# A graph layer on one core: the first panel's second product placed inside the second panel's first, with other orders of work at both ends

**Profiler page.** One profiled execution on the slowest core, in us unless ns is written; L12 is line 12 of the kernel. 1 busy time (PEld: TensorE's weight loads), 2 busy tenths in 40 slices (PEclk: granted clock), 3 DMA queues, 4 the chain that ended last, 5 costly groups with the idle time before them and its releaser, 6 DMA issues.

```text
span 398.1 us, 8138 instructions
## 1 busy us (share of the span) xinstructions
PE 370.6 (93%) x3660; PEld 141.3 (36%) x3660; DVE 269.7 (68%) x181; ACT 174.8 (44%) x245; POOL 104.8 (26%) x107
## 2 busy tenths in 40 slices
PE   0698996999999999999999999999999999999993
PEld 0434321333343333334333333433333343334463
DVE  4884999998927845892784589378458937840434
ACT  3323860644266064426606432660644266059031
POOL 1221580620160061016006102600610160063005
PEclk9999999999999999999999999999999999999998
DMA  6999999869929966992996699399669939500003
GB/s 177 381 387 387 382 333 334 303 227 390 386 88 393 387 245 236 389 387 84 393 386 243 236 384 386 99 390 387 234 238 389 387 94 381 206 2 2 3 0 132
DMA packets 57842, 108.15 MB, mean 272 GB/s; under 512 B 4048, under 2 KB 6608, under 8 KB 57808
## 3 DMA queue, kind: packets, MB, share of 16 engines
q1 hardware_dynamic: 55920, 107.55, 74.4%
q10 hardware_dynamic: 1888, 0.09, 0.3%
HBM read 106.32 MB, written 1.31 MB: 270 GB/s over the span
## 4 chain that ended last, share of the span: by engine, by line
PE 64%; DMA 13%; SPq 11%; issue 7%; POOL 4%; POOLq 0%
PE tT_ps L586 28%; PE h_ps L612 28%; DMA sets<-in_adj_dram 11%; SPq L235 10%; PE h_ps L597 8%; POOL rest_kept L309 2%; DMA rest<-in_adj_dram 2%; POOL x_sb L331 1%; SPq L231 1%; SPq L242 1%; POOLq L58 0%; POOL sets L319 0%; POOL sets L321 0%; POOL sets L317 0%; POOL sets L314 0%
## 5 line engine op out<-in xcount | busy, mean ns | idle before, releaser
L493 DVE STREAM_TRANSPOSE sets<-sets 128x2048 f32<-128x2048 f32 x80 | 177.6, 2277 | 28.2 <-PE tT_ps L586 28.2
L586 PE MATMUL tT_ps<-sets,e_sb 128*64 128x512 f32 x640 | 144.0, 599 | 1.7 <-DMA sets<-in_adj_dram 1.4
L309 POOL COPY rest_kept<-rest 32x1024 f32<-32x1024 f32 x80 | 82.7, 1034 | 227.2 <-PE h_ps L597 222.9
L612 PE MATMUL h_ps<-sets,t_rep 32*64 32x512 f32 x2304 | 125.9, 589 | 0.0
L366 ACT ACTIVATE rest_kept<-rest 32x1024 f32<-32x1024 f32 x80 | 84.4, 1054 | 24.6 <-PE h_ps L597 23.4
L500 DVE STREAM_TRANSPOSE rest_kept<-rest_kept 128x2048 f32<-128x2048 f32 x20 | 44.9, 2285 | 67.6 <-POOL rest_kept L309 52.2
L586 PEld LDWEIGHTS tT_ps<-sets,e_sb 128*64 128x64 f32 x640 | 44.4, 138 | 96.3 <-issue 85.6
L612 PEld LDWEIGHTS h_ps<-sets,t_rep 32*64 32x64 f32 x2304 | 50.3, 132 | 74.9 <-issue 74.9
L385 ACT ACTIVATE t_rep<-tT_sb 32x512 f32<-32x512 f32 x72 | 45.3, 629 | 47.2 <-PE h_ps L612 45.0
L373 ACT ACTIVATE tT_sb<-tT_ps 64x512 f32<-64x512 f32 x10 | 5.9, 594 | 95.8 <-PE tT_ps L586 95.8
L586 PE MATMUL tT_ps<-rest,e_sb 128*64 128x512 f32 x160 | 36.3, 593 | 3.3 <-DMA rest<-in_adj_dram 3.3
(11 more groups left out here) (51 smaller groups left out, 104.9 us busy)
## 6 DMA issues: line engine op xcount, KB each, us to landing
sets<-in_adj_dram SPq DMA_DIRECT2D x80, 1024.0 KB, 14.1
rest<-in_adj_dram SPq DMA_DIRECT2D x20, 1024.0 KB, 7.5
x_sb<-in_x_dram SPq DMA_DIRECT2D x5, 256.0 KB, 3.9
out_dram<-x_sb SPq DMA_DIRECT2D x10, 128.0 KB, 1.8
sets<-in_L_gnn_W_u_dram SPq DMA_DIRECT2D x2, 16.0 KB, 4.5
sets<-in_L_gnn_W_i_dram SPq DMA_DIRECT2D x2, 16.0 KB, 4.1
gamma_sb<-in_L_gnn_ln_gamma_dram ACTq DMA_DIRECT2D x1, 32.0 KB, 5.3
beta_sb<-in_L_gnn_ln_beta_dram ACTq DMA_DIRECT2D x1, 32.0 KB, 5.8
```

The lines of the kernel that those rows point to most:

```text
L309: pool.tensor_copy(dst, src).then_inc(moved_pool, 1)
L493: nc.vector.transpose(tile, tile).then_inc(turned, 1)
L586: last = nc.tensor.matmul(tT_ps[p % 2][half * D:(half + 1) * D, :], e_sb[:, g * RB + r, :], nat_rows(p, g)[:, r, :], start=(g == 0 and r < ...
L612: last = nc.tensor.matmul(h_ps[a][j * D:(j + 1) * D, :], reps(p)[part, q * SUB + b, :], set_rows(p, j)[part, :, column:column + Q], start= ...
```

**Starting point.**

| | us |
|---|---|
| median of 3 runs (lowest, highest) | 400.3 (400.07, 403.88) |
| the profiled execution's own time | 399.88 |
| its span in the profile | 398.1 |
| PE busy | 370.6 (93%) |
| DVE busy | 269.7 (68%) |
| ACT busy | 174.8 (44%) |
| POOL busy | 104.8 (26%) |
| granted TensorE clock, mean share of full speed | 0.995 |
| DMA, mean over the span | 272 GB/s |

**Computes.**

```python
h = jnp.maximum(_layernorm(x, axis=-1), 0.0)          # x: 5120 x 64
# in _L0_gnn_ref, with ego_embeddings = h and adj 5120 x 5120:
u = par_u[0] * par_u[1] * (diag_u[:, None] * ego_u @ W_u) + ego_u      # first 2048 rows
i = par_i[0] * par_i[1] * (diag_i[:, None] * ego_i @ W_i) + ego_i      # other 3072 rows
e = jnp.concatenate([u, i], axis=0)
h = adj @ (adj.T @ e)
mu = jnp.mean(h, axis=-1, keepdims=True)
var = jnp.var(h, axis=-1, keepdims=True)
out = (h - mu) * jax.lax.rsqrt(var + LN_EPS) * ln_gamma + ln_beta + res
# and the result is x + out
```

**Change tried.** The prologue's steps of the five units are interleaved on VectorE and ScalarE, and GpSimd's additions to x are put off behind its block moves of panels 0 and 1. The diagonals are loaded as rows and transposed by TensorE. TensorE runs 20 products of the identity with itself at first, whose results nobody reads. The rest of panel 0 gets a place of its own, in the buffer of the half panel (2, 0), and the loads and the waits on buffers follow. On TensorE, main0 and rest0 stand between the first five and the last five groups of t1. At the end each centring product of 128 rows becomes two of 64 rows, which share one 64 x 128 matrix pair; h is copied out of the banks in halves, the last `sum_rest` is split between the centring products, the last pair is added by VectorE, and its second group is stored by ScalarE's queue.

```diff
+        def rest_rows(p):
+
+            if p == 0:
+                return set_rows(2, 0)[:, SET - REST_RB:, :]
+            return rest[:, :, :]
...
-            if p < 2:
+            if p < 3:
...
-            return EGO[:, k * BANK:(k + 1) * BANK]
+            return rest_kept[:, k * BANK:(k + 1) * BANK]
...
+        def final_ps(k):
+            return two_ps[(3, 0, 1, 3, 0)[k]].rearrange("p j (r m d) -> p j r m d", m=2, d=D)
+
+        def final_rows(k, m):
+            return two_ps[(3, 0, 1, 3, 0)[k]].rearrange("p j (r m d) -> p (j r) m d", m=2, d=D)[:, :, m, :]
...
 
             load_x(0)
             load_x(1)
+            load_x(2)
+            natural(0, 0)
             sp.wait_ge(w_zeroed, 1)
...
                     sp.dma_start(w_blk[half * D:(half + 1) * D, s, half * D:(half + 1) * D], Wm[:, :]).then_inc(w_in, 16)
-            for u in range(2, PAIRS):
-                load_x(u)
+            natural(0, 1)
+            load_x(3)
+            natural(0, 2)
+            load_x(4)
+            natural(0, 3)
             def load_set(p, j):
                 n = 2 * p + j
                 if n == set_slot(2, 0):
                     sp.wait_ge(e_ready, PAIRS)
+                    sp.wait_ge(res_summed, PAIRS)
+                    sp.wait_ge(t_summed, t_count(0, REST[-1]))
+                    sp.wait_ge(moved_act, 1)
+                    sp.wait_ge(moved_pool, POOL_STEPS)
                 if n >= SETS:
                     sp.wait_ge(main_done, MAIN_TILES * ((n - SETS) // 2 + 1))
                 for k in range(SET_GROUPS):
                     natural(p, j * SET_GROUPS + k)
...
             def load_rest(p):
-                if p:
+                if p >= 2:
                     sp.wait_ge(t_summed, t_count(p - 1, REST[-1]))
...
-            for p in range(2):
-                load_set(p, 0)
-                load_set(p, 1)
-                load_rest(p)
-            for p in range(2, PANELS):
+            load_set(0, 1)
+            load_rest(0)
+            load_set(1, 0)
+            load_set(1, 1)
+            load_rest(1)
+            load_set(2, 0)
+            load_set(2, 1)
+            load_rest(2)
+            for p in range(3, PANELS):
...
             for k in range(PAIRS):
-                sp.wait_ge(out_ready, k + 1)
-                for g in BANKS[k]:
-                    dst = out[g * ROWS:(g + 1) * ROWS, :].rearrange("(p r) d -> p (r d)", p=P)
-                    src = x_sb[:, g * RB:(g + 1) * RB, :].rearrange("p r d -> p (r d)")
+                if k == PAIRS - 1:
+                    sp.wait_ge(last_ready, 1)
+                else:
+                    sp.wait_ge(out_ready, k + 1)
+                for g in BANKS[k][:1 if k == PAIRS - 1 else 2]:
+                    dst, src = stores(g)
                     sp.dma_start(dst, src).then_inc(stored, 16)
             sp.wait_ge(stored, 16 * 2 * PAIRS)
...
-            for u in range(PAIRS):
-                pool.wait_ge(ego_ready, u + 1)
...
+                else:
+                    pool.wait_ge(e_ready, PAIRS)
                 for s in POOL_MOVES:
...
+                if p == 0:
+                    pool.wait_ge(ego_ready, PAIRS)
+                    pool.wait_ge(moved_pool, moved)
+                    for u in range(PAIRS):
+                        pool.tensor_tensor(unit(x_sb, u), unit(x_sb, u), rows64(ego_rows(u)),
+                                           ALU.add).then_inc(res_summed, 1)
+                if p == 1:
+                    pool.wait_ge(affine_in, 16 * 2)
+                    pool.wait_ge(moved_pool, moved)
+                    for u in range(PAIRS):
+                        pool.tensor_tensor(unit(x_sb, u), unit(x_sb, u), per_column(beta_sb[:, :]),
+                                           ALU.add).then_inc(res_ready, 1)
...
+            pool.tensor_tensor(centring[:, 1, :], centring[:, 0, :], gamma_sb[:, :], ALU.mult).then_inc(c_ready, 1)
+
+            for k in range(PAIRS - 1):
+                rows = pair_rows(k)
...
+            for groups, diag, par in ((slice(0, USER_GROUPS), diag_u, par_u), (slice(USER_GROUPS, GROUPS), diag_i, par_i)):
+                count = groups.stop - groups.start
+                act.dma_start(diag_rows[groups, :], diag.rearrange("(g n) -> g n", g=count)).then_inc(diag_in, 16)
+                act.dma_start(par_sb[groups, :], par.rearrange("(o n) -> o n", o=1).to_broadcast([count, 2])).then_inc(diag_in, 16)
...
             squares(0)
-            for u in range(PAIRS):
-                root(u)
-                act.wait_ge(normed, u + 1)
-                nc.scalar.activation(unit(e_sb, u), rows64(ego_work(u % 2)), ACT.Relu).then_inc(ego_ready, 1)
-                if u + 1 < PAIRS:
-                    squares(u + 1)
-                egoT_copy(u)
-            for t, v in ((gamma_sb, gamma), (beta_sb, beta)):
-                act.dma_start(t[:, :], v.rearrange("(o n) -> o n", o=1).to_broadcast([P, D])).then_inc(affine_in, 16)
-            for p in range(PANELS):
-                if p == 0:
-                    move(0)
-                    take_odd(0)
-                    repeat_t(0)
-                elif p < LAST:
+            root(0)
+            squares(1)
+            relu(0)
+            root(1)
+            egoT_copy(0)
+            squares(2)
+            relu(1)
+            take_diag()
+            egoT_copy(1)
+            root(2)
+            squares(3)
+            relu(2)
+            egoT_copy(2)
+            root(3)
+            squares(4)
+            relu(3)
+            egoT_copy(3)
+            root(4)
+            relu(4)
+            egoT_copy(4)
+            move(0)
+            take_odd(0)
+            repeat_t(0)
+            for p in range(1, LAST):
+                if p > 1:
                     take_odd(p)
-                    move(p)
-                    repeat_t(p)
-                else:
-                    take_odd(LAST)
-                    repeat_t(LAST)
-                    move(LAST)
+                move(p)
+                if p == 1:
+                    take_odd(1)
+                    for t, v in ((gamma_sb, gamma), (beta_sb, beta)):
+                        act.dma_start(t[:, :], v.rearrange("(o n) -> o n", o=1).to_broadcast([P, D])).then_inc(affine_in, 16)
+                repeat_t(p)
+            take_odd(LAST)
+            repeat_t(LAST)
+            move(LAST)
...
             act.wait_ge(main_done, MAIN_TILES * PANELS)
-            for a in range(2):
-                nc.scalar.activation(hT_main[:, :, a, :], h_ps[a][:, :].rearrange("d (s i) -> d s i", i=Q),
-                                     ACT.Copy).then_inc(hT_act, 1)
-            act.wait_ge(rest_summed, PANELS)
-            nc.scalar.activation(hT_last.rearrange("d (r q i) -> d r q i", q=NQ, r=RB),
-                                 h_ps[PAIRS - 1][:, :].rearrange("d (q r i) -> d r q i", q=NQ, r=RB),
-                                 ACT.Copy).then_inc(hT_rest, 1)
+            for half in range(2):
+                rows = slice(half * SET // 2, (half + 1) * SET // 2)
+                for a in range(2):
+                    nc.scalar.activation(hT_main[:, rows, a, :],
+                                         h_ps[a][:, :].rearrange("d (s i) -> d s i", i=Q)[:, rows, :],
+                                         ACT.Copy).then_inc(hT_act, 1)
 
             def out_squares(k):
-                act.wait_ge(h_turned, 2 * k + 1)
+                act.wait_ge(h_centred, 2 * (k + 1))
                 if k >= 2:
                     act.wait_ge(out_summed, k - 1)
-                nc.scalar.activation(work(2 + k % 2), centred_ps(k)[:, :], ACT.Square).then_inc(out_squared, 1)
+                nc.scalar.activation(rows64(work(2 + k % 2)), final_rows(k, 0), ACT.Square).then_inc(out_squared, 1)
...
-            out_root(PAIRS - 1)
+            out_squares(1)
+            out_root(0)
+            out_squares(2)
+            out_root(1)
+            out_squares(3)
+            out_root(2)
+            act.wait_ge(rest_summed, PANELS)
+            nc.scalar.activation(hT_last.rearrange("d (r q i) -> d r q i", q=NQ, r=RB),
+                                 h_ps[PAIRS - 1].rearrange("d (q r i) -> d r q i", q=NQ, r=RB),
+                                 ACT.Copy).then_inc(hT_rest, 1)
+            out_root(3)
+            out_squares(4)
+            out_root(4)
+            act.wait_ge(last_ready, 1)
+            dst, src = stores(BANKS[-1][1])
+            act.dma_start(dst, src).then_inc(stored, 16)
...
+            mean(0)
+            centre(0)
+            mean(1)
+            square_sum(0)
+            centre(1)
+            norm(0)
+            scale_diag()
+            mean(2)
+            square_sum(1)
+            centre(2)
+            norm(1)
+            square_sum(2)
             e_rows(0)
-            normalise(2)
-            for u in range(3, PAIRS):
-                e_rows(u - 2)
-                centre_x(u)
-                normalise(u)
-            e_rows(PAIRS - 2)
-            e_rows(PAIRS - 1)
```

(174 more changed lines are left out.)

97 lines of the change are left out of this document (45 added, 52 removed).

**Outcome.** Faster: a run takes 2.8% less time than it did.

The changed kernel took 390.42 us (median of 4 runs, 389.72 to 391.02) against 401.64 us (median of 4 runs, 400.07 to 403.88) for the kernel before: a ratio of 0.9716, 95% interval 0.9656 to 0.9776. Its profiled execution took 389.72 us, with a span of 387.9 us against 398.1 us, 10.2 us less. The medians differ by 11.2 us: the runs of the kernel before spread over 3.8 us, and its profiled execution (399.88 us) was a short one.

The account below looks back on a forecast made before the run. TensorE hardly idles from about 69 us, so the end moves with when t0, t1, rest0 and main0 finish and what follows the last product. 400.3 - 8.5 - 3 = 388.8 us, range 384.5 to 393.5.

Parts of the forecast that it names:

- The front: Before t2: main0 fills TensorE's wait for data, so t0, t1, rest0 and main0 end at 78.2 instead of 86.7 us, gaining 8.5.
- the turns: VectorE's eight turns of panel 0, about 2.25 us each, and t's own turn end near 52 us; main0 needs the eight.
- The prediction's risk: Panel 0's rest sits in (2, 0)'s buffer; if its load made TensorE wait some 14 us for t2, about 403 us.
- The tail: After the last product: first squares about 2.5 us sooner and the last addition about 0.5 us shorter, together 3 us.
- the last sum of the rest: At the end: with only a quarter of it ahead and copies in halves, first squares start about 2.5 us sooner.
- the last addition on VectorE: At the end: the last addition on VectorE instead of GpSimd saves about 0.5 us, half of 2.48 us with other rounding.

**Why the prediction was right, and what it passed over.**

The time was forecast at 388.8 us (384.5 to 393.5) and is 390.42 us; before it was 401.64 us. Below, t1 is the first product (adj.T @ e) of the second panel, main0 and rest0 the second product of the first panel, t2 the first product of the third.

The main cause of the gain is that TensorE waits less before it can begin t2: that was at 86.65 us before and is at 79.27 us after, 7.4 us sooner. From 20 us to that point it idled 7.1 us before and 1.5 us after. With TensorE's old order put back into the changed kernel t2 began at 82.86 us: 3.8 us are there by earlier loads, and the new order, which puts main0 and rest0 where TensorE would wait for loads, adds 3.6 us. From t2 to the last main product TensorE is full (259.88 of 260 us busy in one long stretch), so this carries through, as forecast. Going through the points:

- **The front (8.5 us forecast, 7.4 us measured).** The chain was forecast as it came: panel 0's turns end, then main0 and rest0 (17.4 us), then the last five groups of t1 (8.6 us). The missing 1.1 us is in its first step: the turns were to end near 52 us and ended at 53.23, and main0 began at 53.28 us after a wait of 1.48 us. The reason given was not whole: the landing of t1's last groups was taken as it was, and the gain put down to main0 filling the wait. With the old order put back, the last of them is used at 63.64 us instead of 67.43, so half of the gain would be there without the new order. How much the new order would bring to the changed kernel with the old, late loads wasn't run.
- **Why the loads come sooner.** With the loads issued in the changed order and GpSimd's additions of beta put off, alone in the kernel before, the last group of t1 came 1.4 us sooner. That is the load of the second rest, issued at 49.13 us instead of 59.23 since GpSimd empties its buffer sooner; the group ahead of it came no sooner. With the diagonals loaded in small pieces again in the changed kernel, beside the old order, the last group came 1.9 us later (65.56 against 63.64 us). The prediction passed over how the diagonals are loaded. The remaining 0.5 us of the 3.8 wasn't separated.
- **The turns.** With the prologue's units one after the other again main0 started 1.8 us later and the span grew by 1.9 us. It is the new order that makes this count: in the order before, the turns ended at 60.25 us and the last load was used at 67.43. The turns end 7.0 us sooner in all; what makes up the rest of that wasn't separated.
- **What the new order needs.** Put alone into the kernel before, it makes it slower: 415.25 us, a ratio of 1.0376. There panel 1's rest is moved behind t1's odd half, the moves end at 97.55 us, the loads behind them leave the DMA queues empty, and TensorE waits 8.06 us. The prediction's risk was of this kind, a load held by a buffer in use, but it named another buffer, the one that panel 0's rest now takes; in the changed kernel TensorE waited for neither. That this is due to the earlier moves and to half panel (2, 1) being issued first is read from the edits and wasn't tried.
- **The tail (3 us forecast, 2.3 us measured).** The mis-sized term is the last sum of the rest, of which only a quarter stands ahead of the centring. The first squares come 2.3 us sooner after the first copies out of the banks (2.11 instead of 4.42 us; 2.5 forecast), but not all of that reaches the end: with that sum whole again the tail is 18.2 us instead of 16.6 us, so the split is worth 1.6 us. The last pair needs the whole sum either way. The other term, the last addition on VectorE, was sized about right (0.5 us forecast): from the last scaling's end to the addition's end it is 1.06 us instead of 1.73, since the addition is 0.2 us shorter and no longer stands behind GpSimd's addition for the pair before; from there to the end of the span it is 0.2 us longer.
- **The idle products** had no term. Without them main0 started 1.3 us later in one execution (span 390.1 us). At most 0.3 us of that can be traced to them; the rest is open.

That the forecast gain of 11.5 us is so near the 11.2 us between the medians is partly luck: between the profiled spans it is 10.2 us, from a front 1.1 us and a tail 0.7 us smaller than forecast and 0.5 us in the middle that had no term.

**What to carry to other kernels.**

Where a stage waits both for loads and for another engine's work, list both arrival times and ask which of them the change moves before giving the gain to a new order: here earlier loads alone, with the old order, kept 3.8 of 7.4 us. A reordering on one engine is only as good as the queues behind it: follow each in-order queue (here ScalarE's moves and SyncE's loads) to see what now stands behind a later event. Loads in pieces of a few bytes at the very start can delay the large ones beside them, though they carry almost nothing: here by 1.9 us at the last group of t1. And when work moves to another engine, count what it stood behind on the old one, not only its own length.

**What the runs showed of the hardware that was not expected.**

In the new order put alone into the kernel before, TensorE had been idle for 5.15 us when main0 began; its first 3.4 us then ran at a granted clock of 0.51, the lower of the two levels (1.2 of 2.4 GHz), and main0 took 15.61 us instead of 13.99 us. In the changed kernel the same wait is 1.48 us, and main0 took 13.99 us. The Trainium skill says in "TensorE: Matmul & The Clock Gate", section "What's actually happening", that half rate is the array's default and activity releases it; this stretch agrees.

The recorded clock does not tell the whole start. These are windows of the kernel before and then of the kernel after:

```profile
10.00:15.00 5.00, 2.98 (x13) 2.32 (x12) 3.83 (x7) 2.05 (x4) 1.03 (x2) 1.00 1.02 369
```

```profile
10.00:15.00 5.00, 3.42 (x16) 2.80 (x16) 3.26 (x7) 2.46 (x6) 0.00 (x0) 0.65 1.06 385
15.00:20.00 5.00, 3.56 (x14) 2.79 (x16) 4.79 (x11) 2.09 (x5) 0.00 (x0) 0.50 1.05 385
```

The kernel before shows 1.00 from 10 to 15 us, but there eight products with W took 2.05 us, and 1.16 us from 25 us on: they ran at the lower rate. In the kernel after the record reads 0.50 from 15 to 20 us with the same 2.07 us for eight. In the changed kernel without its idle products it reads 1.00 all the way from 0 to 25 us, and its first eight took 2.04 us, the next 2.07. So the idle products didn't make those stretches slower than before; a clock row at the start of a kernel is to be read beside the durations. They went with the higher rate for the first unit's transposes (0.66 us instead of 1.09 us); by 15 us TensorE was back at the lower one, after gaps in the prologue.

In the prologue of the kernel before, three VectorE steps on 128x512 elements that each ran beside an addition of GpSimd took 1.72 to 1.73 us; the same form took 0.69 us otherwise. In the changed kernel, where GpSimd adds only behind its block moves, no such step of the prologue took longer than 0.69 us. What that is worth at the end wasn't measured.
